# First attention with two heads on the rows of one stack column, quartered masks, and sums inverted through transfers

### Which function is being tuned?

```python
def _L0_xattn_ref(q, k, v, causal_mask, Wq, bq, Wk, bk, Wv, bv, Wo, bo):
    qh = (q @ Wq.T + bq).reshape(Bq, Sq, H, Dh).transpose(0, 2, 1, 3)
    ...
    attn = jnp.einsum('bhqd,bhkd->bhqk', qh, kh) * scale
    attn = jnp.where(causal_mask[None, None, :, :], -jnp.inf, attn)
    attn = jax.nn.softmax(attn, axis=-1)
    out = jnp.einsum('bhqk,bhkd->bhqd', attn, vh)
    ...
    return out @ Wo.T + bo
...
x = x + _L0_xattn_ref(_layernorm(x, axis=-1), ctx_1024, ctx_1024, mask_SxS2_bk1, ...)
x = x + _L0_ffn_ref(_layernorm(x, axis=-1), ...)
x = x + _L1_xattn_ref(_layernorm(x, axis=-1), ctx_1024, ctx_1024, ...)
x = x + _L1_ffn_ref(_layernorm(x, axis=-1), ...)
```

### What was edited?

Two heads share one column of the stacks, one on rows 0 to 63 (its maximum on row 63) and one on rows 64 to 127 (on row 127), so that the products of scores and maxima contract over 64 and 63 rows. The mask of a step is added by four products with 64x64 tiles, two of them from a copy of the mask with its row halves exchanged. Each step holds two maxima; four of a group's sixteen are computed two groups ahead. The sums of three groups in four go by a transfer to 128 rows x 16, are inverted there, go back by a transfer, and the reciprocals are spread by the product; the fourth group's are still inverted as 128x512.

```diff
-        q_stack = sb("q_stack", [P, H0, S], F32R)
-        k_stack = sb("k_stack", [P, H0, S], F32R)
+        q_stack = sb("q_stack", [P, PAIR0, S], F32R)
+        k_stack = sb("k_stack", [P, PAIR0, S], F32R)
...
-        STEPS = (("query", "score", "score", "times_v", "maximum"),
-                 ("key", "maximum", "score", "maximum", "score", "maximum"),
-                 ("maximum", "score", "maximum", "score", "times_v", "maximum"),
...
-                 ("score", "score", "turn", "times_v"),
-                 ("sums", "score", "score", "rows"))
+        MAX2, EARLY2 = ("maximum", "maximum"), ("early", "early")
+        SCORE2 = ("score", "score", "bias")
+        STEPS = (("query", *SCORE2, *MAX2, "times_v"),
+                 ("key", *SCORE2, *MAX2),
+                 (*SCORE2, *MAX2, "times_v"),
+                 (*SCORE2, *MAX2),
+                 (*SCORE2, *MAX2, "times_v"),
+                 (*SCORE2, *MAX2),
+                 (*SCORE2, "times_v", "turn", *EARLY2),
+                 ("sums", *SCORE2, *EARLY2, "rows"))
...
+            def bring(half, group, n):
+                stack, parts = halves[n]
+                at = PAIR0 // 2 * (half % 2) + G0 // 2 * group
+                for k, part in enumerate(parts):
+                    for side in range(2):
+                        src = HALF * group + SLOT * side
+                        sp.dma_start(stack[HALF * side + DH0 * k:HALF * side + DH0 * (k + 1), at:at + G0 // 2, :].bitcast(F32),
+                                     part[src:src + SLOT, n, :].bitcast(F32)).then_inc(stacked[group].sem, 16)
+
             def stack(b, half):
-                at = 8 * (half % 2)
-                for n, (stack, parts) in enumerate(halves):
+                for n in range(2):
                     split_ready.wait(sp, b, 2 * half + n + 1)
-                    for k, part in enumerate(parts):
-                        sp.dma_start(stack[DH0 * k:DH0 * (k + 1), at:at + G0, :].bitcast(F32),
-                                     part[0:P // 2, n, :].bitcast(F32)).then_inc(stacked[0].sem, 16)
+                    bring(half, 0, n)
...
+            def spread_out_sums(b, g):
+                o_read.wait(act, b, g + 1)
+                act.dma_start(sums[:], o_norm[DH0:P:SLOT, g, :]).then_inc(sums_in.sem, 16)
+
+            def gather_reciprocals(b, g):
+                if g:
+                    norm_ready.wait(act, b, g)
+                inverted.wait(act, b, g + 1)
+                act.dma_start(recip_rows[DH0:P:SLOT, :], inverse[:]).then_inc(rows_in.sem, 16)
...
-            def normalize(b, fill, freed, g):
+            def invert(b, g):
+                sums_in.wait(dve, b, 16 * (g + 1))
+                dve.reciprocal(inverse[:], sums[:]).then_inc(inverted.sem, 1)
+
+            def normalize(b, fill, g):
                 m = fill.bank()
-                if g:
-                    norm_ready.wait(dve, b, g)
+                m_full.wait(dve, b, fill.n)
+                dve.tensor_tensor(o_norm[:, g, :], o_norm[:, g, :], m, ALU.mult).then_inc(norm_ready.sem, 1)
...
-                done(pe.matmul(m, q_stack[0:MAX_ROW, h, P * t:P * (t + 1)], k_stack[0:MAX_ROW, h, :],
+                done(pe.matmul(m, q_stack[rows, pair, P * t:P * (t + 1)], k_stack[rows, pair, :],
                                start=True, stop=True))
...
-                pe.matmul(p_s[:, slot, i, :], k_stack[:, h, P * kt:P * (kt + 1)], q_stack[:, h, :],
+                rows, pair = slice(HALF * i, HALF * (i + 1)), G0 // 2 * g + slot
+                pe.matmul(p_s[:, slot, i, :], k_stack[rows, pair, P * kt:P * (kt + 1)], q_stack[rows, pair, :],
                           start=True, stop=False)
-                mm = pe.matmul(p_s[:, slot, i, :], ident_b[:], bias_k[:, kt, :], start=False, stop=True)
-                if i == 1:
-                    mm.then_inc(s_full.sem, 1)
+
+            def add_mask(j):
+                kt, slot = j // 2, j % 2
+                for i, bias in ((0, bias_k), (1, bias_s)):
+                    for half in range(2):
+                        keys = slice(HALF * half, HALF * (half + 1))
+                        rows = keys if i == 0 else slice(HALF * (1 - half), HALF * (2 - half))
+                        mm = pe.matmul(p_s[keys, slot, i, :], ident_b[rows, rows], bias[rows, kt, :], start=False, stop=True)
+                mm.then_inc(s_full.sem, 1)
```

More of the change, by code:

```diff
@@ L26 @@
 NG0 = H0 // G0
-DATA0 = 3 * DH0
-MAX_ROW = P - 1
+HALF = P // 2
+PAIR0 = H0 // 2
+MAX_ROW = HALF - 1
 MASKED = 2.0 ** 120
@@ L104, in attention0 @@
         bias_k = sb("bias_k", [P, NT, S], BF16)
+        bias_s = sb("bias_s", [P, NT, S], BF16)
         least_masked = sb("least_masked", [P, NT])
@@ L113, in attention0 @@
         minus_half = sb("minus_half", [P, NT])
-        zero = sb("zero", [P, H0])
+        zero = sb("zero", [P, PAIR0])
         full = sb("full", [P, 2, S])
@@ L122, in attention0 @@
         scratch = sb("scratch", [P, M_BANKS, S], BF16)
-        mx = sb("mx", [P, G0 * NT])
+        mx = sb("mx", [P, 2, G0 * NT])
         neg_max = sb("neg_max", [G0 * NT, P], F32R)
         recip = sb("recip", [P, S])
+        sums, inverse = sb("sums", [P, G0 * S // P]), sb("inverse", [P, G0 * S // P])
+        recip_rows = sb("recip_rows", [P, S])
         o_norm = sb("o_norm", [P, NG0, S])
@@ L130, in attention0 @@
         p_o = ps("p_o", [P, S])
-        STEPS = (("query", "score", "score", "times_v", "maximum"),
-                 ("key", "maximum", "score", "maximum", "score", "maximum"),
-                 ("maximum", "score", "maximum", "score", "times_v", "maximum"),
-                 ("maximum", "score", "maximum", "score", "maximum"),
-                 ("maximum", "score", "maximum", "score", "times_v", "maximum"),
-                 ("maximum", "score", "maximum", "score", "maximum"),
-                 ("score", "score", "turn", "times_v"),
-                 ("sums", "score", "score", "rows"))
+        MAX2, EARLY2 = ("maximum", "maximum"), ("early", "early")
[8 more added lines that the diff above has]
+                 ("sums", *SCORE2, *EARLY2, "rows"))
+        N_EARLY = 2 * len(EARLY2)
         PARTS = len(STEPS)
@@ L158, in steps @@
                     continue
+                if what == "early" and g + 2 >= NG0 and not ahead:
+                    continue
                 yield what
-        FILLS = {"query": 1, "key": 1, "maximum": 1, "turn": 1, "rows": NT, "sums": 1}
-        DVE_FILLS = {"maximum": 1, "rows": NT, "sums": 1}
+        FILLS = {"query": 1, "key": 1, "maximum": 1, "early": 1, "turn": 1, "rows": NT, "sums": 1}
+        DVE_FILLS = {"maximum": 1, "early": 1, "rows": NT}
         def fills(kinds, last_g=NG0 - 1):
             return sum(kinds.get(w, 0) for g in range(last_g + 1) for j in range(PARTS) for w in steps(g, j, True))
-        BEFORE = NT + 2 + 2 + N_MAX + 1
-        DVE_BEFORE = NT + 2 + N_MAX
+        BEFORE = NT + 2 + 2 + N_MAX + 1 + N_EARLY
+        DVE_BEFORE = NT + 2 + N_MAX + N_EARLY
         AT_END = 2 + 1 + NT // 2
@@ L185, in attention0 @@
         split_ready = Count(sem("split_ready"), 4)
-        stacked = [Count(sem("stacked_first"), 16 * 12), Count(sem("stacked_last"), 16 * 12)]
+        stacked = [Count(sem("stacked_first"), 16 * 24), Count(sem("stacked_last"), 16 * 24)]
         mx_ready = Count(sem("mx_ready"), NG0)
@@ L194, in attention0, with maximum_of @@
         norm_ready = Count(sem("norm_ready"), NG0)
+        sums_in = Count(sem("sums_in"), 16 * (NG0 - 1))
+        inverted = Count(sem("inverted"), NG0 - 1)
+        rows_in = Count(sem("rows_in"), 16 * (NG0 - 1))
+        exchanged = sem("exchanged")
         block = ctx.enter_context(nc.Block())
+        def maximum_of(i):
+            return i % 2, i // 2 % NT, i // (2 * NT)
         class Fill:
@@ L223, in _ @@
             halves = ((q_stack, (hi, hi, lo)), (k_stack, (hi, lo, hi)))
+            def bring(half, group, n):
[6 more added lines that the diff above has]
+                                     part[src:src + SLOT, n, :].bitcast(F32)).then_inc(stacked[group].sem, 16)
             def stack(b, half):
-                at = 8 * (half % 2)
-                for n, (stack, parts) in enumerate(halves):
+                for n in range(2):
                     split_ready.wait(sp, b, 2 * half + n + 1)
-                    for k, part in enumerate(parts):
-                        sp.dma_start(stack[DH0 * k:DH0 * (k + 1), at:at + G0, :].bitcast(F32),
-                                     part[0:P // 2, n, :].bitcast(F32)).then_inc(stacked[0].sem, 16)
+                    bring(half, 0, n)
             def stack_last(half):
[L236 to L240, removed]
+                for n in range(2):
+                    bring(half, 1, n)
             def bring_maxima(b, g):
                 nm_ready.wait(sp, b, g + 1)
-                at = G0 * (g % NG0)
-                sp.dma_start(q_stack[MAX_ROW:P, at:at + G0, :].bitcast(F32), neg_max[:].bitcast(F32))\
+                at = G0 // 2 * (g % NG0)
```

(98 more changed lines are left out.)

### What did one profiled run look like?

One profiled execution on the slowest core, in us unless ns is written; L12 is line 12 of the kernel. 1 busy time (PEld: TensorE's weight loads), 2 busy tenths in 40 slices (PEclk: granted clock), 3 DMA queues, 4 the chain that ended last, 5 costly groups with the idle time before them and its releaser, 6 DMA issues. The chain is left out here.

```text
span 1573.6 us, 18479 instructions
## 1 busy us (share of the span) xinstructions
PE 1415.7 (90%) x5850; PEld 774.2 (49%) x5850; DVE 916.3 (58%) x1738; ACT 483.5 (31%) x678; POOL 452.9 (29%) x261
## 2 busy tenths in 40 slices
PE   5989899899861999985999999999999999998997
PEld 2335335353360666652444445444544455435886
DVE  5666676666442222226476665766476655777677
ACT  2443343434310222220333332333233332331231
POOL 3000000000025000022254553545354543454443
PEclk8999999999865999995899999999999999979999
DMA  7520223112037899845655554555355552610001
GB/s 170 151 42 11 44 40 51 32 11 41 1 117 256 261 311 317 313 152 112 110 72 90 77 82 61 87 82 72 56 80 89 82 83 41 131 41 21 0 1 54
DMA packets 66631, 151.38 MB, mean 96 GB/s; under 512 B 13376, under 2 KB 24128, under 8 KB 59904
## 3 DMA queue, kind: packets, MB, share of 16 engines
q1 hardware_dynamic: 63920, 143.29, 42.4%
q0 software_dynamic: 2640, 7.21, 1.4%
HBM read 75.49 MB, written 10.22 MB: 54 GB/s over the span
## 5 line engine op out<-in xcount | busy, mean ns | idle before, releaser
L1116 POOL TENSOR_TENSOR a_probs<-a_probs 128x1024 f32<-128x1024 f32 x128 | 304.9, 2382 | 389.1 <-PE a_p_mo L1786 388.6
L1188 ACT ACTIVATE a_probs<-a_p_s 128x1024 f32<-128x1024 f32 x160 | 164.0, 1025 | 347.7 <-PE a_p_s L1772 347.7
L422 DVE CUSTOM_DVE_ANT_0 a_scratch<-a_p_m,a_bias_q 128x512 bf16<-128x512 f32 x256 | 163.1, 687 | 78.0 <-PE a_p_m L577 78.0
L1420 DVE TENSOR_REDUCE a_max_ctx<-a_p_mo 128x1 f32<-128x512 f32 x256 | 161.6, 685 | 79.5 <-PE a_p_mo L1743 79.5
L332 ACT ACTIVATE a_probs<-a_p_s 128x1024 f32<-128x1024 f32 x128 | 130.6, 1025 | 141.5 <-PE a_p_s L602 141.0
L1786 PE MATMUL a_p_mo<-a_probs,a_v 128*64 128x512 f32 x512 | 140.8, 629 | 0.0
L577 PE MATMUL a_p_m<-a_k_stack,a_q_stack 127*128 127x512 f32 x256 | 128.0, 543 | 13.8 <-DVE a_mx L422 7.0
L1771 PE MATMUL a_p_s<-a_q_hh,a_k_hl 128*128 128x512 f32 x256 | 130.6, 510 | 0.0
L600 PE MATMUL a_p_s<-a_q_stack,a_k_stack 128*128 128x512 f32 x256 | 115.8, 481 | 2.9 <-DMA a_q_stack<-a_neg_max 2.9
L1443 DVE RECIPROCAL a_recip<-a_p_mo 128x512 f32<-128x512 f32 x32 | 107.4, 3355 | 6.2 <-PE a_p_mo L1795 5.4
L1772 PE MATMUL a_p_s<-a_q_lm,a_k_h 65*128 65x512 f32 x256 | 103.8, 405 | 0.0
(11 more groups left out here) (214 smaller groups left out, 2107.2 us busy)
## 6 DMA issues: line engine op xcount, KB each, us to landing
a_w<-in_L_w SPq DMA_DIRECT2D x46, 1024.0 KB
a_q_hh<-a_hi SPq DMA_DIRECT2D x64, 256.0 KB, 5.4
a_k_hl<-a_hi SPq DMA_DIRECT2D x64, 128.0 KB, 6.1
a_k_hl<-a_lo SPq DMA_DIRECT2D x64, 128.0 KB, 6.5
a_k_h<-a_hi SPq DMA_DIRECT2D x32, 256.0 KB, 7.9
a_q_lm<-a_lo SPq DMA_DIRECT2D x32, 256.0 KB, 6.7
a_ctx_t<-in_ctx_t SPq DMA_DIRECT2D x8, 512.0 KB, 5.7
a_q_stack<-a_hi SPq DMA_DIRECT2D x32, 128.0 KB, 3.8
```

What stands on the lines that cost most here:

```text
L422: dve.tensor_tensor_reduce(scratch[:, fill.n % M_BANKS, :], m, bias_q[:, i % NT, :], 1.0, -3.0e38, ALU.add, ALU.max, mx[:, i:i + 1]).then_ ...
L1116: pool.tensor_tensor(probs[:, kt], probs[:, kt - 1], probs[:, kt], ALU.add)\
L1188: act.activation(probs[:, kt, :, :], p_s[:, (KT1 * p + kt) % 2, :, :], ACT.Exp).then_inc(exp_done.sem, 1)
L1420: dve.tensor_reduce(max_ctx[:, NT * head + t:NT * head + t + 1], m, AX, ALU.max)\
```

### What were the times without the change?

| | |
|---|---|
| time, median of 3 runs | 1568.5 us (1567.02 to 1577.18) |
| profiled execution | 1575.36 us, span 1573.6 us |
| TensorE busy | 1415.7 us (90%) |
| VectorE busy | 916.3 us (58%) |
| ScalarE busy | 483.5 us (31%) |
| GpSimd busy | 452.9 us (29%) |
| bytes moved by DMA | 151.38 MB |
| from 245 to 268 us (23 us of the first attention): TensorE, VectorE, ScalarE busy | 21.93, 14.99, 9.87 us, granted clock 1.00 |

### Did it help?

Change in run time: -1.5%.

The changed kernel takes 1551.35 us (median, 1540.11 to 1556.50), the kernel before beside it 1572.53 us: ratio 0.9854, 95% interval 0.9815 to 0.9894. That is 21 us less, where 70 were forecast.

The account below looks back on a forecast made before the run. TensorE was taken to bound the first attention. From 1568.5 us, 90 were taken off for overlapped heads and 20 added for waits on the stacks, giving 1498 us, 1462 to 1532 in 8 cases of 10.

Parts of the forecast that it names:

- TensorE bounds the first attention: First attention, about 44 to 420 us: TensorE sets the pace, 0.70 us per score, so 1.40 us per two-head step.
- a step costs 0.70 us, so 128 steps give 90 us: First attention: overlapped scores, maxima and four mask tiles cut a two-head step by 0.70 us, 90 us over 128 steps.
- three 64-row products of the second attention: Evidence for overlap: these start within 0.3 us, where one after another they would need 0.47 us.
- VectorE (1.28 us of maxima a step) and ScalarE (1.02) fit with little slack: First attention: both engines' work fits the shortened two-head step, so steps should come every 1.4 to 1.6 us.
- TensorE's wait for the stacks: Stack transfers, twice as many at 0.59 us issue each: 2.5 us wait on each of eight groups, 20 us given back.
- losing the reciprocal makes room on VectorE: First attention: VectorE loses the 3.36 us reciprocal of three groups in four; no separate term in the sum.

### Why the change gave 21 us and not 70

The main cause: TensorE's steps got shorter by far less than the overlap of the heads promised. The two scores, the mask and the two maxima of a step were to take 0.70 us and took 1.00, because a set of overlapped products between tiles of other shapes holds TensorE 0.33 us instead of 0.24; and VectorE's three banks hold TensorE besides, so that two steps with one product with the values came every 3.6 us instead of 2.8 to 3.2. With the mask in the scores' tile shape (half of it left out) the three sets took 0.71 us and the kernel 1536 us, with maxima over half the keys 1538, with both 1524, against 1551: 15, 13 and 27 us, each known to some 10 us. In the profiles, from the second to the last turn of the maxima (the transpose that ends the maxima of a group of four heads), where only the first attention runs, it is 12, 4 and 20 us.

- Said: TensorE bounds the first attention, and a step of two heads costs 1.40 us for scores, masks and maxima. Right for the kernel before: from turn to turn in one group without other work, 210.55 to 228.67 us, TensorE was busy 17.65 of 18.12 us.
- Said: if scores, mask tiles and maxima overlap, a step costs 0.70 us, so 128 steps give 90 us. This step failed. The overlap came, also for the four mask tiles, but the three sets (slots) of a step take 1.00 us, so a step saves 0.40 us and not 0.70 before any wait (51 us over 128 steps, an estimate). The evidence was misread: three 64-row products of the second attention that start within 0.3 us show two overlapped and the third a slot later, and that slot was already near 0.3 us. The mask in the scores' shape brought the three slots to 0.71 us. That run has half as many mask products too, but a change of shape alone shows in it as well: the same two scores take 0.33 us to the mask behind the product with the values, whose tiles are 128x32, and 0.24 behind maxima of their own shape. So the two changes of shape can make up the missing 0.3 us a step; that the number of mask products adds nothing, no run isolates. In the Trainium skill, TensorEngine Tiling (Array Packing), under Key Properties, says that changing the tiling mode, not just the tile, drains the engine; it gives no time. By the slots here a change costs some 0.15 us, half of the 0.29 us a step.
- Said: VectorE (1.28 us of maxima a step) and ScalarE (1.02) fit with little slack, and steps come every 1.4 to 1.6 us. They did not fit: two steps with one product with the values took 3.64 us, 1.82 each. Busy shares hid that TensorE wants two banks at once and then leaves VectorE idle during the product with the values, 1.06 us at 206 us of the changed kernel's trace. Removing the shape changes alone made the two steps 3.3 to 3.6 us, halving the maxima alone 3.34, both 3.04. The products with the values then waited for exponentials, 9.8 us without the shape changes and 13.8 with both edits, where the changed kernel has 2.1. Three limits stood close together. The Trainium skill's TensorEngine Tiling (Array Packing), under PSUM Bottleneck, says that after a fourfold TensorE speedup the PSUM copy may become the bottleneck. Here two tiles side by side were enough for the maxima's reads of PSUM to hold TensorE, as the 3.34 us of the halved maxima show.
- Said: TensorE's wait for the stacks, into which transfers bring queries and keys, gives back 20 us, 2.5 on each of eight groups. Nearly right: 15.6 us, seven waits of 2.2 on average. With the early maxima a step later it fell to 8.1 us, the time by 6, within its uncertainty.
- Said: losing the reciprocal makes room on VectorE; the sum gave it no term. It did much more: with the 128x512 reciprocals put back the packed kernel took 1583 us, 32 more and a little above the kernel before, while the sums' part alone in the kernel before gave 10 us. The packed schedule has early maxima behind the reciprocal and cannot bear it; the old one had no maxima in that step. So the packing itself, which was to give 70 us, gave some 12 on top of the sums' part.
- Not foreseen: the granted clock. The same 101 TensorE instructions of a group, between two turns of the maxima in the changed kernel (length; busy time and instructions of TensorE, its weight loads, VectorE, ScalarE and GpSimd; then the granted clock, DMA share, GB/s), and the wait for the key stack in each of the two groups:

```profile
197.80:215.40 17.60, 15.51 (x101) 5.33 (x101) 11.26 (x35) 8.68 (x9) 0.00 (x0) 1.00 0.23 54
289.17:310.81 21.64, 19.55 (x101) 6.26 (x101) 11.44 (x36) 8.79 (x9) 0.00 (x0) 0.76 0.19 44
```
```profile
199.76 0.50 PE L639 MATMUL a_p_m<-a_k_stack,a_q_stack 63*128 63x512 f32 x2 [2.10 <-DMA a_k_stack<-a_hi]
291.13 0.79 PE L639 MATMUL a_p_m<-a_k_stack,a_q_stack 63*128 63x512 f32 x2 [2.09 <-DMA a_k_stack<-a_hi]
```

At 0.76 the group took 4 us longer. Both groups hold the same wait, so the wait alone does not settle it; but of the changed kernel's seven groups with this wait five ran below 1.00 (0.76 to 0.91), and of the seven others none. From the second to the last turn the mean went from 0.98 to 0.95. Summing the groups that ran longer than their like at full clock gives some 9 us after and 5 before, so this accounts for about 4 us, worked out and not isolated by a run.

The profiles place the gain where the reciprocals stood: the time from turn to turn in which the rows of the next sequence are turned went from 28.2, 29.0 and 26.6 us to 22.3 each, the one with a sequence's end from 36.1, 37.0 and 35.9 to 33.6, 33.6 and 33.3; the others hardly changed. The sums' part alone already brings the first kind to 23.9 each. One of the others shows why they did not: from one product with the values to the next, such a group took 4.16, 4.94, 4.58 and 4.44 us before (from 210.35 us) and 7.45, 3.59, 3.59 and 2.97 after (from 196.40 us). Three pairs of steps became 3.8 us shorter, and the pair behind the turn, where the wait for the key stack and the early maxima stand, 3.3 us longer.

What stays open: the two causes that runs isolated make 27 of the 49 us missing against the forecast, with an uncertainty of some 10 us, and the wait for the stacks was already counted in the forecast. The rest was not isolated. What the run with both edits still shows are the waits for exponentials, which grew once the shape changes were gone, and the clock; no run took those away.

### What carries over to other kernels?

Price overlapped tile products by the distance of slot to slot in the very order of tile shapes that the loop will have, not by how close the members of one slot start. When one engine is to get twice as fast, lay the next engines' work over its new step in time, buffers included: a share of 60% is no slack if the work comes in bursts. And judge parts of a change together: here one part alone gave 10 us and the other alone lost 6 to 8, and together they gave 21.

### What did the runs show of the hardware?

- Four bf16 products on the four 64x64 tiles, two of them into the same bank, start within 0.01 us of each other, and the next instruction starts 0.33 us later.
- A change between 64x128 and 64x64 tiles costs about 0.15 us: three slots 1.00 us with two changes, 0.71 without (and with two mask products instead of four). Behind a change from 128x32 to 64x128 tiles the next slot was 0.33 us, behind none 0.24.
- Issuing a transfer took SyncE 0.59 us for 64 KB as for 128 KB, ScalarE 0.55 us for the sums' 8 KB; halving the size of the query stack's transfers brought the time from issue to landing from 3.8 to 2.2 us, and twice as many took twice as long to issue.
- A maximum over every second column of a bank took 0.35 us instead of 0.61 from one to the next.
- The granted clock of a group with a 2.1 to 2.6 us wait of TensorE was below 1.00 in five of seven cases, and 1.00 in all seven groups without it.
